# The negative identity product ahead of the scores in each attention turn

### What does this kernel compute?

```python
scores = jnp.einsum('bhtd,bhsd->bhts', q, k) / SCALING      # 8 half-heads of 64
probs = jax.nn.softmax(scores, axis=-1).reshape(b, H, 2, t, t)
diff = probs[:, :, 0] - lam * probs[:, :, 1]
attn = jnp.einsum('bhts,bhsd->bhtd', diff, v)
```

### Which lines change?

In each turn the wait for `diff_hi`, the wait for the previous low copy and the negative identity product come ahead of `pe_scores` in TensorE's order. Nothing else is changed.

```diff
         def pe_turns(pe, b, mode):
             for jl in turns(mode):
                 piece = jl % QT
-                if live(mode, jl, 0):
-                    pe_scores(pe, b, jl)
                 if live(mode, jl, LOW):
                     j = STEPS * b + jl - LOW
                     pe.wait_ge(hi_done, j + 1)
...
                     t = (jl - LOW) % QT
                     own = diff_hi[(jl - LOW) // QT % 2][:, HALF_TILES:, t * P : t * P + P]
                     nc.tensor.matmul(ps_t[:, HALF_TILES:, :], neg_ident[:], own, start=False, stop=True, skip_group_check=True).then_inc(rest_done, 1)
+                if live(mode, jl, 0):
+                    pe_scores(pe, b, jl)
                 if piece == 0:
                     pe_gate(pe, b, jl, mode)
```

### Where does the old version spend its time?

How to read it: one execution, slowest core, us unless ns; L and a number is a source line. 1 busy time by engine, 2 the same in 40 slices (tenths; PEclk the granted TensorE clock), 3 DMA queues, 4 the chain that set the end, 5 groups by cost and what they waited for, 6 DMA issues and landing times. The chain is left out here.

```text
span 3492.9 us, 57614 instructions
## 1 busy us (share of the span) xinstructions
PE 3248.4 (93%) x17410; PEld 2585.4 (74%) x17410; DVE 2492.3 (71%) x3686; ACT 1947.4 (56%) x3427; POOL 1332.6 (38%) x2153
## 2 busy tenths in 40 slices
PE   8999995899999999999999997859999999999998
PEld 7888883577677777777777775648888888888876
DVE  6777775789999898989999896425555555555544
ACT  2222223777778787878788785314444444444434
POOL 0000000026666666666666666642222222222222
PEclk9999996999999999999999998979999999999999
DMA  6666665446565665656566565236677777777775
GB/s 249 224 224 228 223 225 170 122 129 172 148 174 157 163 164 155 172 153 175 156 164 165 155 171 170 89 99 193 200 210 214 204 216 217 211 209 212 214 247 205
DMA packets 339104, 641.55 MB, mean 184 GB/s; under 512 B 39008, under 2 KB 137888, under 8 KB 335024
## 3 DMA queue, kind: packets, MB, share of 16 engines
q1 hardware_dynamic: 301152, 574.51, 53.6%
q0 software_dynamic: 34112, 47.45, 7.5%
q10 hardware_dynamic: 3600, 16.78, 1.2%
HBM read 422.90 MB, written 215.94 MB: 183 GB/s over the span
## 5 line engine op out<-in xcount | busy, mean ns | idle before, releaser
L986 DVE TENSOR_REDUCE att_neg_max<-att_ps_s 128x1 f32<-128x1024 f32 x512 | 599.6, 1212 | 51.9 <-PE att_ps_s L759 51.8
L875 ACT ACTIVATE sh_plain_room<-att_ps_s,att_neg_max 128x1024 f32<-128x1024 f32 x512 | 569.9, 1115 | 112.9 <-DVE att_neg_max L986 90.6
L759 PE MATMUL att_ps_s<-sh_room 64*128 64x512 f32 x3072 | 439.3, 418 | 73.3 <-ACT sh_plain_room L875 38.1
L1074 POOL DMA_INDIRECT slots<-att_entry,att_slot x384 | 390.9, 1018 | 155.0 <-issue 99.9
L759 PEld LDWEIGHTS att_ps_s<-sh_room 64*128 64x128 f32 x3072 | 291.2, 190 | 179.8 <-issue 143.6
L921 DVE SCALAR_TENSOR_TENSOR sh_plain_room<-sh_plain_room,att_weight 128x1024 f32<-128x1024 f32 x256 | 337.3, 1318 | 0.0
L86 PE MATMUL exp_ps_ab<-sh_room 128*128 128x512 f32 x792 | 324.3, 409 | 12.5 <-DVE exp_z L220 6.6
L715 PE MATMUL att_ps_t<-att_ident,sh_plain_room 128*128 128x128 f32 x2048 | 297.8, 280 | 27.3 <-ACT sh_room L813 17.8
L1597 POOL DMA_INDIRECT total<-exp_ye,exp_rows x64 | 108.3, 1693 | 554.7 <-ACT exp_ye L1466 425.6
L88 PE MATMUL exp_ps_ab<-sh_room 128*128 128x512 f32 x792 | 312.4, 394 | 0.0
L87 PE MATMUL exp_ps_ab<-sh_room 128*128 128x512 f32 x792 | 312.1, 394 | 0.0
(11 more groups left out here) (281 smaller groups left out, 8148.2 us busy)
## 6 DMA issues: line engine op xcount, KB each, us to landing
sh_plain_room<-in_w_t SPq DMA_DIRECT2D x64, 1408.0 KB, 6.3
sh_room<-k_parts SPq DMA_DIRECT2D x260, 256.0 KB
sh_room<-v_parts SPq DMA_DIRECT2D x64, 1024.0 KB
sh_room<-q_parts SPq DMA_DIRECT2D x260, 128.0 KB
v_parts<-proj_v_out SPq DMA_DIRECT2D x64, 512.0 KB, 3.3
x_parts<-att_x_t SPq DMA_DIRECT2D x64, 512.0 KB, 2.9
sh_plain_room<-in_w_t SPq DMA_DIRECT2D x64, 512.0 KB, 4.2
sh_room<-x_parts SPq DMA_DIRECT2D x15, 2048.0 KB, 12.7
```

The costliest lines, as they stand in the source:

```text
L759: last = nc.tensor.matmul(ps_s[s][:, cols], q_buf[q % 2][rows, q_part, q_cols], k_buf[q % 2][rows, k_part, cols], start=m == 0, stop=m == 2)
L875: nc.scalar.activation(prob[s][i][:], ps_s[s][:], ACT.Exp, bias=neg_max[:, s, i : i + 1], accum_out=total).then_inc(exp_done[s], 1)
L986: nc.vector.tensor_reduce(neg_max[:, s, i : i + 1], ps_s[s][:], AX.X, ALU.max, negate=True).then_inc(max_done[s], 1)
L1074: nc.gpsimd.indirect_dma_start(slots, bass.IndirectOffsetOnAxis(ap=slot[four][:, c : c + 1], axis=0), entry[four][:, c, :], None, bounds_c ...
```

### How fast was the old version?

| | before |
|---|---|
| time, median of 3 runs | 3492.09 us (3491.49 to 3496.78) |
| profiled execution: time, span | 3494.64 us, 3492.9 us |
| granted TensorE clock, mean | 0.976 |
| TensorE matmul busy (PE) | 3248.4 us, 93% |
| VectorE busy (DVE) | 2492.3 us, 71% |
| ScalarE busy (ACT) | 1947.4 us, 56% |
| GpSimd busy (POOL) | 1332.6 us, 38% |

### What was expected?

It took the attention turns' chain across engines to bound the kernel: 4 x 6.49 + 0.78 = 26.7 us per four turns, 2.9 us more than before, over 64 fours +188 us. Forecast 3682 us, range 3635 to 3735 us.

### Did it help?

The edit cost 6.5% of the run time.

| | before | after |
|---|---|---|
| time, median of 6 runs | 3491.91 us (3491.49 to 3499.25) | 3719.9 us (3716.03 to 3723.4) |
| profiled execution, span | 3492.9 us | 3714.3 us |
| granted TensorE clock, mean | 0.976 | 0.968 |
| TensorE busy (PE) | 3248.4 us, 93% | 3283.9 us, 88% |
| VectorE busy (DVE) | 2492.3 us, 71% | 2502.6 us, 67% |

The kernel is slower by 228 us: ratio 1.0649, 95% interval 1.0637 to 1.0662. The engines are about as busy in microseconds as before, and every share is lower: the time went into waiting, not into work.

A forecast was written before the change was run, and what follows sets the result against it.

The forecast's parts named there:

- The cast and the product lie beside the chain today and enter it: Attention turns: the next scores would wait for ScalarE's 1.01 us cast and the negative identity product, making turns 6.49 us.
- the chain: In each attention turn: scores 1.66 us, row maxima 2.36 us, two exponentials, then the next turn's scores.
- The scores start 0.25 us behind the product, half of its length: TensorE, each turn: the product's estimated head start over the scores, half of its 0.50 us because matmuls overlap.
- the sum: New turn: head start 0.25, scores 1.66, maxima 2.36, second exponential 1.11, cast 1.01, handovers 0.1, together 6.49 us.
- Four handovers cost 0.1 us together: Between the engines in each new turn: some 0.1 us in all for four handovers.
- Two of four turns are longer, by 0.46 and 0.32 us: ScalarE: one turn in four has x1_t's cast first (0.46 us), one the gate's exponential between the large ones (0.32 us).
- Four turns take 23.82 us before, 2.9 us less than the 26.7 us to come: Attention turns: 23.82 us per four read from the rows, 26.7 us forecast; over 64 fours +188 us.
- What is gained is hidden inside the terms: The earlier ScalarE copy L813 and VectorE's subtraction behind the scores add no separate gain to the forecast; no size given.
- TensorE's own work still fits: Attention turns: TensorE's own work, at most some 6.5 us a turn, still fits in the new turn.
- The rival: Next scores already wait for TensorE's earlier work until the cast ends; order free, about 3485 us; no separate chance given.

The follow-up runs named there:

- a second such product: Same-size zero-matrix product added just before the negative identity product: 3761.61 us in the changed kernel (ahead of the scores), 3507.74 us in the kernel before (behind them).

### Why was the prediction right, and which term was too small?

The main cause of the 228 us is that the scores of each turn had to wait for ScalarE's cast of the transposed difference, which stands behind the second exponential, and so the cast entered the ring of scores, maxima, exponentials and next scores that each of the 256 turns runs through. Two runs show it. With only the wait for the cast put ahead of the scores, and the product left behind them, the kernel took 3672.59 us against 3490.91 us before, 182 us more or 80% of the loss (the medians of the turns give 180 us). With the changed order and the cast cut in two, so that the product waits for 0.58 us of casting instead of 1.00 us, it took 3595.64 us instead of 3719.9 us. The prediction was 3682 us, from 3635 to 3735 us; the measured 3719.9 us lies inside. Point by point:

- *The cast and the product lie beside the chain today and enter it.* Right. From the second exponential to the next scores four turns took 6.25 us before and 10.81 us after (sums of medians). The idle time shows the same: TensorE waits 257.9 us ahead of the product, until the cast ends, where it waited 0.4 us before.
- *The scores start 0.25 us behind the product, half of its length.* This term failed: they start 0.43 us behind it. The 0.18 us too little are nearly all of what a plain turn, the first and third of each four, takes above the sum: 6.68 us and not 6.49 us. That put the forecast 256 x 0.19 = 49 us too low. Half of its length is indeed what the product itself costs: the scores start 0.48 us behind the cast with the product between and 0.24 us without it, and a second such product moves them by 0.24 us. What the sum left out is that the scores start 0.24 us behind the cast even with nothing between, and the product only 0.05 us behind it. The Trainium skill, page TensorE: Matmul & The Clock Gate, section "Wait — 56ns, not 53.3ns?", gives 215.7 ns from start to start for back-to-back matmuls of 512 columns at full clock; the trace of the kernel after has 0.23 us between two such matmuls (starts at 1593.20 and 1593.43 us), a little more.
- *Four handovers cost 0.1 us together.* Right as the sum counts them: 1.66 + 2.36 + 1.11 + 1.01 us of work and the measured 0.43 us leave 0.11 us of the 6.68, and 0.05 us of it lies between the cast's end and the product. The Trainium skill, page Perfetto Trace Analysis, section "Tensor Engine Instruction (MATMUL, LD_WEIGHTS)", has the reported end of a matmul as an estimate, with the acknowledgement and the semaphore's way behind it, and its reported start behind the wait and the queue; that such gaps lie outside the durations is what the trace shows here, though it cannot say which part of the 0.24 us is which.
- *Two of four turns are longer, by 0.46 and 0.32 us.* Right: 7.17 - 6.68 = 0.49 us where ScalarE casts the layer norm's turned output x1_t ahead of the cast, 6.96 - 6.68 = 0.28 us where it makes the gate's exponential between the two large ones.
- *Four turns take 23.82 us before, 2.9 us less than the 26.7 us to come.* The 23.82 us was one stretch; the medians make 23.95 us, 0.13 us more, which takes 8 us off. The terms give 4 x 6.49 + 0.78 - 23.82 = 2.92 us, so 187 us and not the 188 that were written, and 3492 + 188 is 3680, not 3682; neither slip matters beside the range. 187 + 48 - 8 = 227 us (48 for 27.49 - 26.74 = 0.75 us in four turns), the medians' sum.
- *What is gained is hidden inside the terms.* Right: the time from the scores to the first exponential fell from between 2.95 and 3.32 us to an even 2.96 us, 0.93 us in four turns.
- *TensorE's own work still fits.* Right, but for the turns at the lower clock below: the cast waits for the transposes for 6.0 us in all. The rival, that TensorE arrives late at the scores anyway so that the order is free, falls with it: the median start of the scores before lay 0.27 to 1.18 us ahead of the cast's end.

TensorE's clock is a further part that the prediction left out. In the kernel after, full speed was not granted throughout the attention turns. Windows of its trace (us, busy time of each engine with instructions, granted clock PEclk, DMA share, GB/s):

```profile
core 0: us, PE busy (x) PEld busy (x) DVE busy (x) ACT busy (x) POOL busy (x), PEclk, DMA share, GB/s
1583.00:1590.00 7.00, 6.18 (x34) 4.29 (x34) 6.05 (x15) 4.75 (x12) 6.00 (x12) 1.00 0.07 17
1590.00:1597.00 7.00, 5.43 (x35) 4.12 (x34) 5.51 (x11) 4.96 (x10) 3.19 (x6) 1.00 0.22 77
1597.00:1604.00 7.00, 7.00 (x37) 5.83 (x37) 5.26 (x9) 3.15 (x7) 1.88 (x6) 0.60 0.95 240
...
700.00:2300.00 1600.00, 1374.14 (x8333) 1019.33 (x8332) 1292.11 (x2206) 1092.68 (x2229) 861.70 (x1470) 0.98 0.53 141
```

and the same long stretch of the kernel before:

```profile
700.00:2100.00 1400.00, 1344.88 (x8328) 1011.64 (x8329) 1280.87 (x2209) 1113.09 (x2227) 871.37 (x1484) 1.00 0.61 161
```

Right behind a turn with only 5.43 us of busy TensorE in 7.00 the granted clock was 0.60 over the stretch, so most of it at the lower of the two levels, 1.2 instead of 2.4 GHz; the scores took 1.99 us there and not 1.66, the eight transposes 1.97 and not 1.04, and the cast waited 0.97 us for them: in that turn TensorE ended last. Between 750 us and the end of the attention turns the trace has 51 us at the lower level after and 7 us before. By an estimate from these figures the 44 us more cannot cost over half of themselves, 22 us, even with each of them on the critical path. Of turns 64 to 254 the eight that saw the lower clock take 12 us more than the medians after, the one before 3 us. The clock's share was not isolated; it is small beside the 227 us that the medians, which leave such turns out, give.

### What carries over to other kernels?

When engines hand a tile around a ring, look at what each instruction waits for and not only at how long it takes: an instruction of 0.5 us moved ahead of the ring's next link brings everything that it waits for with it, here a 1.00 us cast on another engine. Where one engine's queue holds both the ring's link and side work, put the link first and the side work behind it: the second product cost 16.8 us there and 42 us in front; where the side work must come first, make what it waits for as short as possible, as the half cast does. In a sum over a ring count the start of an instruction behind a wait as a term of its own, read from a place in the trace where an engine did wait. And set a sum of medians beside the whole stretch that it stands for: here one agreed to the microsecond with a measured difference that it did not explain.

### What did the runs show of the hardware that was not expected?

- The start behind a wait has its own price: the product started 0.05 us after the cast that it waited for, but the scores, released by the same cast with nothing between, 0.24 us after it (medians over all turns). What differs is, among other things, that the scores stand behind three waits there and have weights of 64 rows instead of 128; what makes the 0.19 us was not tried.
- The same matmul of 0.5 us cost 42 us ahead of the scores and 16.8 us behind them, 256 of them each time (59 and 35 us by the medians of the turns), on an engine that without them was 88% busy in the first order and 93% in the second. The share of busy time pointed the wrong way: the fuller queue took the extra work at less than half of the price.
- An engine with more idle time ran its remaining work at a lower clock at times: 51 us at 1.2 GHz in the attention turns after, 7 us before (from 750 us on in both), and 7 us again with the cast cut in two. No single long idle time goes with it: the longest in that stretch was 1.73 us after and 1.96 us before.
- With the wait alone put ahead of the scores TensorE stood still for 2.84 us in the middle of the scores, for no wait that the profile shows, and for 2.0 to 2.8 us in five turns more, each the first of a pass of 32; the six turns took 11.2 to 13.1 us. The cause is open.
